# A ternary feed-forward stage put into one straight block, with the clamp and rounding addition of its inner activations on GpSimd

## The diff under test

The stage becomes one block without a loop. LayerNorm uses the PSUM tile `p_t` of the block; it normalises and rounds the tokens group by group, with the weight statistics, the ternary w1 and the first group's convolution in between on DVE. The ternary w2 is made on POOL. The four groups are written out, and the last one takes no next group with it. In the rounding of the inner activations POOL does the middle pass (lower clamp and addition of the rounding constant), over four buffers `hr` in place of two; DVE keeps the scaling and the last pass, in the order scale 0, 1, 2, cast 0, scale 3, cast 1, 2, 3. Addresses of `m.X` and `m.xnT` are constants in place of register values.

```diff
-    def round_tokens(self, dve):
-        XN, amax, inv, up, down = self.m.XN, self.amax, self.inv, self.up, self.down
-        chain = Count(dve, self.own)
-        dve.wait_ge(self.xn_ready, B)
-        chain.after(dve.tensor_reduce(amax[:], XN[:], AX.X, ALU.max, apply_absolute_value=True))
-        chain.after(dve.tensor_scalar(amax[:], amax[:], 1e-5, None, ALU.max))
-        chain.after(dve.reciprocal(inv[:], amax[:]))
-        chain.after(dve.tensor_scalar(up[:], inv[:], 127.0, None, ALU.mult))
-        chain.after(dve.tensor_scalar(down[:], amax[:], 1.0 / 127.0, None, ALU.mult))
-        chain.after(dve.tensor_tensor(XN[:], XN[:], up[:].unsqueeze(2).to_broadcast([S, B, D]), ALU.mult))
-        chain.after(dve.tensor_scalar(XN[:], XN[:], ROUND, None, ALU.add))
-        chain.after(dve.tensor_scalar(XN[:], XN[:], ROUND, 127.0, ALU.subtract, ALU.min))
-        for i in range(B // 4):
-            x = XN[:, 4 * i:4 * i + 4, :]
-            dve.scalar_tensor_tensor(out=x, in0=x, scalar=-128.0,
-                                     in1=down[:, 4 * i:4 * i + 4].unsqueeze(2).to_broadcast([S, 4, D]),
-                                     op0=ALU.max, op1=ALU.mult).then_inc(self.rounded, 4)
+    def round_group(self, dve, chain, i):
+        b = slice(4 * i, 4 * i + 4)
+        x, amax, inv, up, down = self.m.XN[:, b, :], self.amax[:, b], self.inv[:, b], self.up[:, b], self.down[:, b]
+        wide = [S, 4, D]
+        dve.wait_ge(self.xn_ready, 4 * i + 4)
+        chain.after(dve.tensor_reduce(amax, x, AX.X, ALU.max, apply_absolute_value=True))
+        chain.after(dve.tensor_scalar(amax, amax, 1e-5, None, ALU.max))
+        chain.after(dve.reciprocal(inv, amax))
+        chain.after(dve.tensor_scalar(up, inv, 127.0, None, ALU.mult))
+        chain.after(dve.tensor_tensor(x, x, up.unsqueeze(2).to_broadcast(wide), ALU.mult))
+        chain.after(dve.tensor_scalar(x, x, ROUND, None, ALU.add))
+        chain.after(dve.tensor_scalar(down, amax, 1.0 / 127.0, None, ALU.mult))
+        chain.after(dve.tensor_scalar(x, x, ROUND, 127.0, ALU.subtract, ALU.min))
+        dve.scalar_tensor_tensor(out=x, in0=x, scalar=-128.0, in1=down.unsqueeze(2).to_broadcast(wide),
+                                 op0=ALU.max, op1=ALU.mult).then_inc(self.rounded, 4)
     def vector(self, dve):
         if self.first:
             self.statistics(dve, h)
         for h in range(2):
             self.normalise(dve, self.HALVES[h])
...
+    GROUPS = B // BG
+    HR = 4
...
-        hr = a.sb("hr", [P, 2, GT])
+        hr = a.sb("hr", [P, HR, GT])
...
-        def prefetch(sp):
-            for dst, name in ((w1[:], "L1_w1T"), (w2[:], "L1_w2T"), (cw[:], "L1_conv_w"), (cb[:], "L1_conv_b")):
-                sp.dma_start(dst, m.d[name]).then_inc(loaded, 16)
-        layernorm_phase(nc, m, "ln3", quantize=True, prefetch=prefetch)
...
+        ln = LayerNorm(nc, m, Scope(nc, ctx, "ln3"), p_t, quantize=True)
...
-        def fori_groups(eng, body):
-            with eng.Fori(0, B // BG // 2) as it:
-                for par in range(2):
-                    body(par, 2 * it + par)
+        @block.sync
+        def _(sp):
+            for dst, name in ((w1[:], "L1_w1T"), (w2[:], "L1_w2T"), (cw[:], "L1_conv_w"), (cb[:], "L1_conv_b")):
+                sp.dma_start(dst, m.d[name]).then_inc(loaded, 16)
         @block.tensor
         def _(pe):
             def hidden(gi, c):
-                pe.wait_ge(conv_done, HC * gi + c + 1)
+                if HC * gi + c >= 2:
+                    pe.wait_ge(conv_done, HC * gi + c - 1)
+                pe.wait_ge(ln.xnT_ready, gi + 1)
                 nc.tensor.matmul(p_h[c % 2][:, :, 0:S], w1q[:, c * P:(c + 1) * P],
-                                 m.xnT[:, bass.ds(BG * gi, BG), :], start=True, stop=True).then_inc(h_psum, 1)
+                                 m.xnT[:, BG * gi:BG * (gi + 1), :], start=True, stop=True).then_inc(h_psum, 1)
...
+            def factor_rows(gi):
                 pe.wait_ge(diag_ready, BG * (gi + 1))
-                pe.wait_ge(scaled, HC * (gi + 1))
+                if gi > 0:
+                    pe.wait_ge(scaled, HC * gi)
                 for i in range(BG):
                     mm = nc.tensor.matmul(p_u[:, i * S:(i + 1) * S], m.ones[0:S, 0:P], diag[:, i, :],
                                           start=True, stop=True)
                 mm.then_inc(u_psum, 1)
-                turn(1 - par, gi + 1)
-                for c in range(2):
-                    hidden(gi + 2, c)
+            def down_products(gi):
+                pe.wait_ge(w2_ready, 1)
                 pe.wait_ge(hq_ready, HC * (gi + 1))
-                pe.wait_ge(added, BG * (gi + 1))
+                if gi > 0:
+                    pe.wait_ge(added, BG * gi)
...
             pe.wait_ge(asum_ready, 2)
             nc.tensor.matmul(p_u[:, 0:2], m.ones[:, 0:P], asum[:], start=True, stop=True).then_inc(wsum, 1)
+            ln.tensor(pe, range(0, BG))
             pe.wait_ge(w_ready, 1)
-            for c in range(HC):
+            for c in range(2):
                 hidden(0, c)
+            ln.tensor(pe, range(BG, 2 * BG))
+            for c in range(2, HC):
+                hidden(0, c)
+            ln.tensor(pe, range(2 * BG, B))
+            pe.wait_ge(ln.xnT_ready, GROUPS)
             turn(0, 0)
             for c in range(2):
                 hidden(1, c)
-            fori_groups(pe, group)
+            for gi in range(GROUPS):
+                if gi + 1 < GROUPS:
+                    for c in range(2, HC):
+                        hidden(gi + 1, c)
+                factor_rows(gi)
+                if gi + 1 < GROUPS:
+                    turn((gi + 1) % 2, gi + 1)
+                if gi + 2 < GROUPS:
+                    for c in range(2):
+                        hidden(gi + 2, c)
+                down_products(gi)
...
-            def middle(par, gi):
+            def middle(par, gi, between=()):
                 for c in range(HC):
                     n = HC * gi + c
                     act.wait_ge(h_psum, n + 1)
+                    if gi > 0:
+                        act.wait_ge(hs_ready, HC * (gi - 1) + c + 1)
                     act.activation(hconv[:, c, :, :], p_h[c % 2][:, :, 0:S], ACT.Identity,
                                    bias=cb[:, c:c + 1], scale=cw[:, c, 1:2]).then_inc(conv_mid, 1)
+                    for i in between[c:c + 1]:
+                        ln.scalar(act, i)
                     if c >= 1:
                         silu(par, gi, c - 1)
                 silu(par, gi, HC - 1)
             def silu(par, gi, c):
-                act.wait_ge(conv_done, HC * gi + c + 3)
+                act.wait_ge(conv_done, HC * gi + c + 1)
+                if gi >= 2:
+                    act.wait_ge(hq_ready, HC * (gi - 2) + HC)
                 act.activation(hs[:, par, c, :, :], hconv[:, c, :, :], ACT.Silu).then_inc(hs_ready, 1)
             act.preload_act_table(ACT.Silu)
-            middle(0, 0)
-            fori_groups(act, lambda par, gi: middle(1 - par, gi + 1))
+            act.wait_ge(loaded, 64)
+            ln.scalar(act, [0])
+            middle(0, 0, [[], [1], [], [2, 3]])
+            for gi in range(1, GROUPS):
+                middle(gi % 2, gi)
...
+            def scale_up(gi, c):
+                n = HC * gi + c
+                if n >= HR:
+                    dve.wait_ge(hq_ready, n - HR + 1)
+                dve.tensor_tensor(hr[:, c % HR, :], hs[:, gi % 2, c, :, :].rearrange("p b s -> p (b s)"), p_u[:, 0:GT],
+                                  ALU.mult).then_inc(scaled, 1)
             def to_8_bits(gi, c):
                 n = HC * gi + c
-                x = hr[:, c % 2, :]
-                dve.wait_ge(scaled, HC + n + 1)
-                dve.tensor_scalar(x, x, -128.0, ROUND, ALU.max, ALU.add).then_inc(rounded, 1)
+                x = hr[:, c % HR, :]
                 dve.wait_ge(rounded, n + 1)
                 dve.tensor_scalar(hq[:, c, :, :].rearrange("p b s -> p (b s)"), x, ROUND, 127.0, ALU.subtract, ALU.min)\
                    .then_inc(hq_ready, 1)
-            def add(par, gi):
+            def rounding(gi):
+                dve.wait_ge(u_psum, gi + 1)
+                if gi > 0:
+                    dve.wait_ge(o_psum, gi)
+                for c in range(HC + 2):
+                    if c < HC:
+                        scale_up(gi, c)
+                    if c >= 2:
+                        to_8_bits(gi, c - 2)
+            def add(gi):
                 dve.wait_ge(o_psum, gi + 1)
                 for i in range(BG):
-                    x = m.X[:, bass.ds(BG * gi + i + 1, 1), :].rearrange("p b d -> p (b d)")
-                    dve.scalar_tensor_tensor(out=x, in0=p_o[0:S, i, :], scalar=down[:, par, i:i + 1], in1=x,
+                    x = m.X[:, BG * gi + i + 1:BG * gi + i + 2, :].rearrange("p b d -> p (b d)")
+                    dve.scalar_tensor_tensor(out=x, in0=p_o[0:S, i, :], scalar=down[:, gi % 2, i:i + 1], in1=x,
```

(82 more changed lines are left out.)

## What the kernel has to compute

```python
def act_quant(x):
    scale = 127.0 / jnp.clip(jnp.max(jnp.abs(x), axis=-1, keepdims=True), 1e-05)
    return jnp.clip(jnp.round(x * scale), -128, 127) / scale

def weight_quant(w):
    scale = 1.0 / jnp.clip(jnp.mean(jnp.abs(w)), 1e-05)
    return jnp.clip(jnp.round(w * scale), -1, 1) / scale

def bit_linear(x, w):
    xq = x + jax.lax.stop_gradient(act_quant(x) - x)
    wq = w + jax.lax.stop_gradient(weight_quant(w) - w)
    return jnp.einsum('bsd,hd->bsh', xq, wq)

# w1 is (512, 128), conv_w (512, 1, 3), w2 (128, 512)
h = bit_linear(x, w1)
h = depthwise_conv1d(h.transpose(0, 2, 1), conv_w, conv_b)
h = h.transpose(0, 2, 1)
h = jax.nn.silu(h)
return bit_linear(h, w2)

# in the caller
x = x + _L1_ffn_ref(_layernorm(x, axis=-1), L1_ffn_w1, L1_ffn_conv_w, L1_ffn_conv_b, L1_ffn_w2)
```

## Where the time went without the edit

| what | value |
|---|---|
| time, median of three (lowest to highest) | 2615.95 us (2613.77 to 2619.77) |
| profiled execution | 2615.96 us, span 2614.1 us |
| busy over the span: PE, DVE, ACT, POOL | 92%, 80%, 66%, 27% |
| the stage: first DVE instruction, first one of the next attention | 917.96 us, 1025.44 us |
| last weight DMA of the stage, issued; landed after | 919.26 us; 2.3 us |
| DVE: token rounding (L146 to L156) | 927.35 to 938.01 us |
| DVE: 16 normalisations L139 | 923.13 us to 927.32 us |
| DVE: first loop body, `outer` begins | 959.91 us |
| DVE: second, third, fourth loop body begin | 976.10, 992.41, 1008.82 us |
| window 1008.8 to 1025.3 (16.5 us), busy | PE 8.55, DVE 14.52, ACT 4.69, POOL 0.00 us |
| granted PE clock in it, and from 960 to 976 us | 0.86, 0.68 |

### One profiled run, no edit

The page is one execution under the profiler, slowest core; times in us unless marked ns, Lnnn a source line. Parts: engine busy times, 40 slices in busy tenths (PEclk is TensorE's granted clock), DMA queues, the critical chain, the costliest instruction groups (busy, mean ns, idle before and its releaser), DMA issues. The chain is left out here.

```text
span 2614.1 us, 57565 instructions
## 1 busy us (share of the span) xinstructions
PE 2394.8 (92%) x19853; PEld 1823.5 (70%) x19853; DVE 2092.8 (80%) x4399; ACT 1724.4 (66%) x4448; POOL 695.6 (27%) x895
## 2 busy tenths in 40 slices
PE   5976799999999946999999999698999999999798
PEld 3663477777777624677777777496777777776798
DVE  4457888888888778888888888578888888887766
ACT  2420377777777723677777777424777777776797
POOL 2000233333333101333333332254333333331000
PEclk9988899999999967999999999798999999999899
DMA  5620323323332201323323332103233233321100
GB/s 148 211 86 5 68 72 92 81 64 87 81 84 55 58 9 37 79 71 92 81 64 86 81 85 66 41 0 74 67 93 81 69 82 82 87 51 35 75 1 14
DMA packets 69849, 182.64 MB, mean 70 GB/s; under 512 B 14232, under 2 KB 41228, under 8 KB 69100
## 3 DMA queue, kind: packets, MB, share of 16 engines
q1 hardware_dynamic: 69584, 179.23, 27.7%
HBM read 71.34 MB, written 0.82 MB: 28 GB/s over the span
## 5 line engine op out<-in xcount | busy, mean ns | idle before, releaser
L937 DVE TENSOR_REDUCE attn_mx<-attn_pmax 100x1 f32<-100x484 f32 (+1 forms) x2304 | 1403.5, 653 | 238.6 <-PE attn_pmax L737 225.1
L1063 ACT ACTIVATE attn_pbuf<-attn_sc 128x400 f32<-128x400 f32 x2304 | 1048.6, 512 | 187.8 <-PE attn_sc L758 183.2
L737 PE MATMUL attn_pmax<-attn_T,attn_R 96*100 96x484 f32 (+1 forms) x2304 | 941.8, 411 | 2.3 <-ACT all_xnT L206 1.8
L758 PE MATMUL attn_sc<-attn_R,attn_T 100*128 100x400 f32 (+1 forms) x2304 | 818.4, 370 | 0.9 <-ACT attn_pbuf L1063 0.9
L737 PEld LDWEIGHTS attn_pmax<-attn_T,attn_R 96*100 96x100 f32 x2304 | 387.4, 169 | 169.7 <-DVE attn_mx L937 95.4
L758 PEld LDWEIGHTS attn_sc<-attn_R,attn_T 100*128 100x128 f32 (+1 forms) x2304 | 421.1, 184 | 89.1 <-ACT attn_pbuf L1063 28.5
L778 PE MATMUL attn_acc<-attn_pbuf,all_vaug 128*32 128x200 f32 x9312 | 477.3, 337 | 2.4 <-ACT attn_pbuf L1063 1.8
L778 PEld LDWEIGHTS attn_acc<-attn_pbuf,all_vaug 128*32 128x32 f32 x9312 | 261.9, 109 | 171.0 <-issue 98.0
L1139 POOL TENSOR_TENSOR attn_clo<-all_cT,attn_chi 128x362 fp32r<-128x362 f32 (+1 forms) x174 | 168.1, 966 | 369.5 <-ACT attn_chi L1025 369.2
L1133 POOL TENSOR_TENSOR attn_R<-attn_ms,all_mask 4x400 fp32r<-4x400 f32 x192 | 164.2, 855 | 271.9 <-ACT attn_ms L1052 268.5
L1125 POOL TENSOR_TENSOR attn_hl<-attn_qb,attn_hl 32x100 fp32r<-32x100 f32 x192 | 75.9, 395 | 588.4 <-ACT attn_hl L1046 588.2
(11 more groups left out here) (337 smaller groups left out, 3056.0 us busy)
## 6 DMA issues: line engine op xcount, KB each, us to landing
attn_T<-attn_khi SPq DMA_DIRECT2D x384, 180.5 KB, 3.8
all_cT<-in_ctxT SPq DMA_DIRECT2D x64, 722.0 KB, 4.2
attn_T<-attn_klo SPq DMA_DIRECT2D x192, 180.5 KB, 3.9
bidaf_cN<-in_ctx SPq DMA_DIRECT2D x16, 704.0 KB
ffn_w<-in_L_fc1T SPq DMA_DIRECT2D x1, 2048.0 KB, 7.8
ffn_w<-in_L_fc2T SPq DMA_DIRECT2D x1, 2048.0 KB, 12.1
ffn_bias<-in_L_bias SPq DMA_DIRECT2D x1, 1024.0 KB
all_X<-in_x SPq DMA_DIRECT2D x1, 800.0 KB
```

The lines of the kernel that those rows point to most:

```text
L737: nc.tensor.matmul(pmax[0:S, k % MR, 0:MC[c]], R[0:KROWS, g, h, :], T[0:KROWS, par, g, at:at + MC[c]], start=True, stop=True).then_inc(max ...
L758: nc.tensor.matmul(sc[0:n, t % SR, 0:GQ], T[0:SROWS, par, g, t * P:t * P + n], R[0:SROWS, g, :, :].rearrange("p h s -> p (h s)"), start=Tr ...
L937: dve.tensor_reduce(mx[:, sp, h, c:c + 1], pmax[0:S, k % MR, 0:MC[c]], AX.X, ALU.max)\
L1063: act.activation(pbuf[:, place(g, t // 2), t % 2, :], sc[:, t % SR, 0:GQ], ACT.Exp)\
```

## Measured

The kernel needs nearly the same time, 0.27% more.

The changed kernel takes 2623.9 us (median of 9 runs, 2621.44 to 2625.72) where the one before takes 2615.95 us (9 runs beside it, 2613.77 to 2619.77): a ratio of 1.0027 with a 95% interval of 1.0018 to 1.0035. It is slower by 8 us, against a forecast of 8 us faster.

A forecast was written before the change was run, and what follows sets the result against it. DVE was taken to set the stage's pace, busy 14.52 of 16.5 us in the fourth body. Terms -8.3 - 1.5 + 1 + 0.5 = -8.3 us on 2615.95 gave 2608 us, range 2602 to 2614.

The forecast's parts named there:

- the removed fifth group: Last body: without the group nobody reads, 8.0 us in place of 16.3, so -8.3 us, the largest term.
- the wait for the second product: Last body, after the rounding: 1.4 us expected for the second product, ahead of the 1.12 us addition.
- the forecast 4.6: Rounding of inner activations: POOL's chain ends it after 4.6 us in place of 5.14.
- a POOL pass costs between 0.38 and 1.05 us, 0.85 as likeliest: Rounding's middle pass on POOL: between half a 128x800 memset, 0.38 us, and a 128x400 tensor-tensor, 1.05 us; 0.85 taken.
- -1.5 us for three bodies: Other three bodies, POOL taking over four 0.37 us passes: about -1.5 us, or +1 us at 1.05 us a pass.
- The forecast's cap on the gain: Bodies: PE's turn, ending just before the reduction, caps the gain from faster rounding near 0.85 us.
- contention would be the way to a slower kernel: POOL passes beside DVE's: 2 us each, four roundings 3.5 us more each, head 3 more; about 2626 us; slower: chance 0.04.
- the head gains nothing and loses 1 us: Stage head: gains little; first reduction at about 957 us, where it starts at 956.11 now, so +1 us.
- clearing more semaphores costs the next attention 0.5 us: Ahead of the next attention: more semaphores to clear may cost 0.5 us.

## Review

### Why the prediction was wrong

The main cause of the slower kernel is the price of POOL's pass. "Lower clamp, then addition" on a 128x400 f32 tile takes 1.68 us on POOL, where DVE did it in 0.37 us. POOL's four passes are a chain of 6.96 us, and DVE waits for it in all four groups: a rounding takes 8.0 us in place of 5.14. With this pass put back on DVE, in the order of before, the changed kernel took 2612.67 us in place of 2623.9: the pass cost 11.2 us, more than everything else brought. The sum of the parts, by runs that each take one step more: the loop written out without the fifth group, with LayerNorm, weights and rounding as before, 2609.14 us (7.6 us gained on 2616.71 us of the kernel before); LayerNorm joined into the block and w2 made on POOL as well, 2612.67 us (3.5 lost); the pass on POOL as well, 2623.9 us (11.2 lost, or 12.0 when the changed kernel is set against the 2615.95 us timed beside it). In the traces the stage grew by 8.8 us: 4.1 in the head, 8.5 in the first three bodies, less 3.8 in the last.

Point by point:

- **That the removed fifth group is the largest gain: right in kind, its size near.** The prediction gave 8.3 us for the last body falling from 16.3 to 8.0 us, of which about 0.5 came from a faster rounding. With the fifth group gone and the rounding still on DVE, the kernel gained 7.6 us (7.0 in the stage of the trace). One term was too small: the wait for the second product, put at 1.4 us, took 2.05. In the changed kernel the last body took 12.4 us and not 8.0, because its rounding took 8.1 us in place of the forecast 4.6.
- **That a POOL pass costs between 0.38 and 1.05 us, 0.85 as likeliest: this is the step that failed.** It took 1.68 us. The bounds came from other instructions on POOL, a memset and a tensor-tensor. Neither bounded a tensor-scalar. In a kernel with eight kinds of pass on the same tile, multiply-and-add took 0.53 us, all others 1.39 to 1.74 us. An instruction with one input was slower than one with two. The forecast took -1.5 us for three bodies and about -0.5 us in the last; in its place stood +2.9 us for each of four roundings. With a pass of 0.53 us (multiply and add in place of clamp and add, so without the clamp) the same structure took 2605.63 us: the pipeline of four buffers was sound, and its operation was not. The forecast's cap on the gain, 0.85 us a body because PE's turn ends just ahead of the reduction, showed there too: two of the three bodies ended in a wait for the turn, of 0.34 and 0.68 us, and were 0.9 and 0.8 us shorter than before; the one without a wait was 1.6 us shorter.
- **That contention would be the way to a slower kernel, POOL's passes taking 2 us each beside DVE's, at about 2626 us: the time was near, the mechanism wrong.** Its terms, 3.5 us more for each of four roundings and 3 us more in the head on the forecast of 2607.65 us, add up to 2624.7 us, and all came out near: a rounding took 3.4 us more than the forecast 4.6, the head 4.1 us more than before, in place of 1 + 3. That is luck, since the cause named for them is not the one that acted: with multiply-and-add beside the same DVE work a pass took 0.53 us, and the first clamp-and-add of the last group took 1.55 us though DVE was idle for its second half. Contention exists but is small. The clamp-and-add passes that begin just after a DVE cast took 1.72 us, 0.17 more than the first ones. In the head, DVE's addition over 100x512 took 0.82 us beside POOL's w2 and 0.43 us without; and with the fast POOL pass DVE's first cast took 0.64 us in place of 0.37. The Trainium skill, SBUF — State Buffer, section "Who interferes with whom", says that a tensor-scalar of VectorE in a two-port mode and a GpSimd instruction lock each other out of a shared pair of ports. The longer rows agree in kind, but not every overlap is longer: DVE's next pass over the same 100x512 (932.15 to 932.58 us) took 0.43 us inside POOL's pass of 931.43 to 933.03 us.
- **That the head gains nothing and loses 1 us: right sign, too small.** It lost 4.1 us in the trace (38.15 to 42.27 us), 3.5 to 4.4 us by times of kernels with and without the joined block. This is a second term that was mis-sized. The order was foreseen: the last two SiLUs and the turn wait for the last token rounding. Not foreseen were the clock of the turn and the passes beside POOL. The windows of the two traces (length, busy time of PE, PEld, DVE, ACT and POOL, granted clock, then DMA) are, changed kernel first:

```profile
946.00:958.00 12.00, 1.86 (x8) 1.24 (x8) 9.21 (x27) 1.57 (x4) 0.00 (x0) 0.57 0.00 0
958.00:962.00 4.00, 3.57 (x18) 3.40 (x19) 0.15 (x1) 0.28 (x1) 0.00 (x0) 0.57 0.00 0
```

```profile
940.00:953.50 13.50, 5.50 (x10) 2.27 (x10) 9.38 (x18) 5.51 (x8) 0.00 (x0) 0.67 0.01 2
953.50:956.20 2.70, 2.09 (x17) 1.99 (x18) 0.10 (x1) 0.54 (x1) 0.00 (x0) 1.00 0.01 3
```

  In the changed kernel PE works 1.86 of 12 us while DVE rounds tokens, then turns the group at a granted clock of 0.57, mostly the 1.2 GHz level: 3.38 us. Before, it turned at 1.00, that is 2.4 GHz: 1.96 us. That is 1.4 of the 4.1 us. With LayerNorm back in a block of its own but w2 on POOL, the turn still ran at 0.50 and took 3.65 us, though the same matmuls ran ahead of it as before (6.66 us busy in 14.6, against 5.50 in 13.5). So neither the join nor PE's idle time in it is shown to decide the clock; what does is left open.
- **That clearing more semaphores costs the next attention 0.5 us: no run shows it.** From its first DVE instruction to the end, the program took 1588.1 us after and 1588.7 us before; over the traces of all kernels timed here this stretch, where their code is the same, lies between 1585.9 and 1589.8 us, so 0.5 us would not stand out.

### What to carry to other kernels

Price an operation on GpSimd by the same instruction with the same pair of operations, never by another kind on that engine; if no row has it, the range of the forecast must hold the slow case. When a pass moves to an idle engine, compare the chain of all its passes with the time the receiving engine had for them: 4 x 1.74 us against a rounding of 5.1 us was lost before anything overlapped. And take the parts of a change separately: here dropping work that nobody read was worth 7.6 us on its own, hidden under a pass that cost 11.2.

### What the runs showed of the hardware that was not expected

- On POOL a 128x400 f32 tensor-scalar took 0.53 us for multiply-then-add and 1.39 us or more for each of seven others, single additions and multiplications included (3.5 ns a column against 1.3). The w2 passes repeat it at 512 columns: 0.69 us for multiply-and-add by a tile's values, 1.93 us for subtract-and-minimum, so the multiplier of 1.0 isn't what makes it fast.
- The Trainium skill, GPSIMD Engine Reference, section "Engine selection", says of one-input elementwise work that it "is roughly line-rate". At one column a cycle of the 1.2 GHz that the Trainium skill, GPSIMD Engine Reference, section "Specifications", states, 400 columns would be an estimate of 0.33 us, and more with the start. The multiply-and-add, 0.53 us, is the only kind that comes near; the others, at 1.39 to 1.74 us, took four to five times the estimate, and the measurement decides.
- The same maximum-and-add took 1.55 us as the first of four passes, or behind a multiply-and-add, and 1.72 us behind one of its own kind. What differs in the rows is DVE: each pass of 1.72 us begins about 0.05 us after a DVE cast has begun, and no pass of 1.55 us does. Where a pass had begun 0.10 us ahead of the cast, it took 1.55 us and the cast 0.63 us in place of 0.37. That the engine which begins second waits would fit these rows, but not the multiply-and-add, which took 0.53 us also when a cast had begun 0.23 us before it. No run here tests it by itself.
